# A graph attention layer: the residual x loaded in two-tile slices during the sums instead of in one transfer ahead of them

### What is the reference?

```python
h = relu(layernorm(x))
ni, nj = h[src], h[dst]
hidden = leaky_relu(ni @ ni_w.T + ni_b + nj @ nj_w.T + nj_b + edge @ e_w.T + e_b, 0.2)
logits = einsum('ehd,hd->eh', hidden.reshape(E, 8, 16), attn_proj)
scores = segment_softmax(logits, src)                 # over the edges of one source node
messages = (concat([nj, edge]) @ msg_w.T + msg_b).reshape(E, 8, 16) * scores[..., None]
agg = segment_sum(messages, src, N).reshape(N, 128)
out = x + agg @ out_w.T + out_b
```

### What was edited?

SyncE no longer issues one transfer for the 48 whole tiles of x. Its part in the 28 iterations is written out as two unrolled iterations, a loop of 24 that ends each iteration with the load of two tiles of x (256 rows, 128 KB), and a loop of the last 2. The small transfer of the rest of x stays ahead of the message loads. At the end SyncE waits for all 25 transfers of x.

```diff
@@ sums
         x_loaded = sem("x_again")
+        X0, XT = 2, 2
+        XN = pl.WHOLE_N // XT
+        assert XN * XT == pl.WHOLE_N and X0 + XN < N_IT
         x_cleared = sem("x_cleared")
...
             def _(sp):
                 rows_of = OfUnits(nc, sp, "row_s", t.unit_row, pl.E)
                 xv = t.xs[:, :].rearrange("p (t f) -> p t f", f=D)
-                sp.dma_start(xv[:, 0:pl.WHOLE_N, :], t.x[0:pl.WHOLE_N * P, :].rearrange(
-                    "(t p) f -> p t f", p=P)).then_inc(x_loaded, 16)
                 sp.wait_ge(x_cleared, 1)
                 sp.dma_start(xv[0:pl.REST_N, pl.WHOLE_N, :],
                              t.x[pl.WHOLE_N * P:pl.N, :]).then_inc(x_loaded, 16)
...
-                staggered(sp, N_IT, [(0, load)], W)
-                sp.wait_ge(x_loaded, 32)
+                def load_all(i):
+                    for u in range(W):
+                        load(i, u)
+
+                def load_x(k):
+                    sp.dma_start(t.xs[:, ds(k * (XT * D), XT * D)].rearrange("p (t f) -> p t f", f=D),
+                                 t.x[ds(k * (XT * P), XT * P), :].rearrange(
+                                     "(t p) f -> p t f", p=P)).then_inc(x_loaded, 16)
+
+                for i in range(X0):
+                    load_all(i)
+                with sp.Fori(0, XN) as k:
+                    load_all(k + X0)
+                    load_x(k)
+                with sp.Fori(X0 + XN, N_IT) as i:
+                    load_all(i)
+                sp.wait_ge(x_loaded, 16 * (XN + 1))
```

### What did one profiled run look like?

The page is one execution under the profiler, slowest core; times in us unless marked ns, Lnnn a source line. Parts: engine busy times, 40 slices in busy tenths (PEclk is TensorE's granted clock), DMA queues, the critical chain, the costliest instruction groups (busy, mean ns, idle before and its releaser), DMA issues. The chain is left out here.

```text
span 2064.5 us, 54951 instructions
## 1 busy us (share of the span) xinstructions
PE 1591.0 (77%) x14343; PEld 1278.0 (62%) x14344; DVE 1483.3 (72%) x3764; ACT 793.7 (38%) x1328; POOL 1155.0 (56%) x1711
## 2 busy tenths in 40 slices
PE   0443888888888888888888864888888854888887
PEld 0212666666666666666666654777777744777776
DVE  2984766666666666666666653888888895888887
ACT  0110334434333444443333433766667631222222
POOL 0000577777777777777777773222222214777775
PEclk9996899999999999999999996999999986999999
DMA  3120565555555555555555544666666627777773
GB/s 98 58 69 1 169 192 187 181 185 184 186 187 185 187 181 191 180 186 186 185 187 185 187 142 118 151 153 154 153 155 154 153 72 192 195 194 194 195 195 101
DMA packets 358292, 330.64 MB, mean 160 GB/s; under 512 B 36058, under 2 KB 304668, under 8 KB 358258
## 3 DMA queue, kind: packets, MB, share of 16 engines
q1 hardware_dynamic: 258402, 188.03, 34.4%
q0 software_dynamic: 37632, 112.05, 15.0%
q10 hardware_dynamic: 62224, 30.16, 5.9%
HBM read 208.06 MB, written 122.44 MB: 160 GB/s over the span
## 5 line engine op out<-in xcount | busy, mean ns | idle before, releaser
L850 POOL DMA_INDIRECT sorted_rows<-rows,place x784 | 784.1, 1000 | 250.3 <-issue 167.7
L955 PE MATMUL psum<-w_edge,feat_t 128*128 128x256 f32 x1568 | 477.9, 386 | 0.0
L900 ACT COPY rows<-psum 128x1024 f32<-128x1024 f32 x196 | 198.4, 1012 | 572.9 <-DMA sorted_rows<-rows,place 475.4
L961 PE MATMUL psum<-windows,dst_hot_t 128*128 128x256 bf16 x2352 | 395.5, 276 | 0.0
L1513 PE MATMUL psum<-wm,one_s 128*128 128x136 f32 x1792 | 268.2, 293 | 58.8 <-DVE one_s L1531 29.4
L961 PEld LDWEIGHTS psum<-windows,dst_hot_t 128*128 128x128 bf16 x2352 | 227.2, 97 | 128.1 <-issue 0.6
L1498 POOL TENSOR_TENSOR wm<-msg,wm 128x512 f32<-128x512 f32 x224 | 235.8, 1057 | 116.5 <-ACT wm L1476 60.6
L1513 PEld LDWEIGHTS psum<-wm,one_s 128*128 128x128 f32 x1792 | 225.0, 192 | 101.9 <-issue 99.0
L955 PEld LDWEIGHTS psum<-w_edge,feat_t 128*128 128x128 f32 x1568 | 236.5, 188 | 10.8
L1016 DVE TENSOR_TENSOR place<-place_f,pad_off 128x4 int32<-128x4 f32 x196 | 32.2, 164 | 289.7 <-DMA sorted_rows<-rows,place 288.2
L1172 POOL TENSOR_TENSOR rel_bf<-half,tile_base 128x4 bf16<-128x4 f32 x224 | 44.7, 199 | 317.2 <-DMA half<-sorted_rows 317.2
(11 more groups left out here) (176 smaller groups left out, 2757.0 us busy)
## 6 DMA issues: line engine op xcount, KB each, us to landing
half<-sorted_rows SPq DMA_DIRECT2D x448, 140.0 KB, 2.7
feat<-in_edge_attr SPq DMA_DIRECT2D x195, 256.0 KB
msg<-sorted_rows ACTq DMA_DIRECT2D x224, 128.0 KB, 3.5
msg<-sorted_rows SPq DMA_DIRECT2D x224, 128.0 KB, 3.4
windows<-dst_table SPq DMA_DIRECT2D x196, 128.0 KB, 2.1
sorted_rows<-rows,place POOLq DMA_INDIRECT x784
dst_table<-bm_out SPq DMA_DIRECT2D x50, 128.0 KB, 1.7
out<-node_a SPq DMA_DIRECT2D x12, 256.0 KB
```

The source lines that it names most:

```text
L850: nc.gpsimd.indirect_dma_start(out=t.rows[:, :], out_offset=bass.IndirectOffsetOnAxis(ap=place[:, u, j:j + 1], axis=0), in_=rows[:, u, j * ...
L900: nc.scalar.copy(rows_view(u), prod_view(u)).then_inc(rows_ready[u], 1)
L955: last = nc.tensor.matmul(to, feat_t[:, u % 2, j * P:(j + 1) * P], t.w_edge[:, :], start=True, stop=not near)
L961: last = nc.tensor.matmul(to, dst_hot_t[:, u % 2, j * P:(j + 1) * P], part, start=False, stop=k == 2)
```

### How long did it take before?

| | |
|---|---|
| time, median of 3 (lowest, highest) | 2065.92 us (2064.42, 2067.1) |
| the profiled execution's own time | 2066.32 us |
| its span in the profile | 2064.5 us |
| busy over the span | TensorE 1591.0 us (77%), VectorE 1483.3 (72%), GpSimd 1155.0 (56%), ScalarE 793.7 (38%) |
| 50 us of the sums, 1850 to 1900 us: busy | TensorE 44.09 us, VectorE 42.98, GpSimd 38.95, ScalarE 11.89 |
| same stretch: granted TensorE clock, DMA engines busy, rate | 1.00, 77%, 195 GB/s |
| 1700 to 1720 us: busy; DMA, rate | TensorE 0.96 us, VectorE 12.78, ScalarE 2.73, GpSimd 0; 47%, 127 GB/s |

### What was predicted before the run?

The prediction took the late message load behind x to bound the sums' start, and the ring of TensorE, VectorE and GpSimd the loop. Terms: -12.4 + 0.5 = -11.9 us, from 2065.9 to 2054.0 us, between 2050.0 and 2059.0.

### What happened to the run time?

Run time went down by 0.55%.

| | before | after |
|---|---|---|
| time, median (lowest to highest) | 2065.17 us (2063.4 to 2067.1) | 2053.79 us (2052.06 to 2054.4) |
| ratio, 95% interval | | 0.9945 [0.9933, 0.9957] |
| span of the profiled execution | 2064.5 us | 2052.6 us |
| SyncE's first message load issued | 1721.03 us | 1711.11 us |
| GpSimd's first product of the sums | 1728.75 us | 1715.24 us |

A forecast was written before the change was run, and what follows sets the result against it.

The forecast's parts named there:

- The start of the stage: At the start of the sums, TensorE starts at 1717.5 us instead of 1729.95, released by the first one-hot tile: 12.4 us earlier.
- SyncE's hold of 9.87 us: At the start of the sums, the tiny transfer behind x holds SyncE 9.87 us; first message load could go 10 us earlier.
- a landing in 3.4 us: At the start of the sums, SyncE's first message load, issued at about 1711 us, lands some 3.4 us later, about 1714.5.
- The cost of the slices: In the sums' loop, 24 slices take SyncE 0.45 to 1.15 us each, 11 to 28 in all, off the path; 0.5 charged.
- The other side: In the loop, message loads queue behind slices, putting their 28 us fully on the path: 2081.5 us; chance of slower 0.05.

### Why was the prediction right?

It said 2054.0 us, between 2050.0 and 2059.0, or 11.9 us less than before, and the kernel takes 2053.79 us, 11.4 us less than the kernel before beside it. The main cause is that the first half messages of SyncE no longer stand behind x, neither in SyncE's queue nor in the DMA engines: with the 48 tiles of x left out altogether the kernel is 12.4 us faster than before (ratio 0.9940 [0.9923, 0.9956]), and the change, with the same bytes loaded in the loop, is 11.4 us faster (0.9945 [0.9933, 0.9957]).

- **The start of the stage.** Forecast: the first message load at about 1711, GpSimd from about 1715, TensorE from 1717.5, released by the first one-hot tile, 12.4 us earlier than before. The profile shows 1711.11, 1715.24 and 1717.68, and the one-hot tile as what TensorE waited for last: 12.3 us. The step that carried it was to ask which of the other inputs of TensorE comes last once the message is early. GpSimd itself starts 13.5 us earlier; 1.2 us of that are worth nothing, since VectorE is still clearing `nodes` until 1717.0 (a memset of 5.72 us), which is now what bounds the start.
- **Hold or bytes.** The prediction told of SyncE's hold of 9.87 us and of a landing in 3.4 us, but not that both of them cost. Before, the first load took 7.7 us from its issue to GpSimd, not 3.4. The runs show two causes that overlap. With SyncE held as long (0.8 us longer, in fact) and no bytes of x moved, the kernel lost 8.8 of the 12.4 us. With the bytes moved and no first message behind them in a queue, since ScalarE issued them all, it still lost 7.6 of the 12.4. Their sum is more than the whole: by the medians, and by the length of the stage in the traces (13.0 us shorter without x, 4.4 without the bytes alone, 5.9 with ScalarE sending the first messages), curing one alone gave less than half of the gain. The Trainium skill says, in DMA: Bandwidth & Descriptors, section Issuing engines are not separate DMA queues, that transfers started by ScalarE, SyncE and GpSimd run on the same 16 DMA engines and interleave. The traces agree: before, with x in flight from SyncE's queue, a message load of ScalarE took up to 12.2 us to land, and in the changed kernel no message load took more than 4.5 us.
- **The cost of the slices.** Forecast: 0.45 to 1.15 us each on SyncE, off the path, 0.5 us charged. Each took 0.75 to 0.80 us of SyncE's time, of which the transfer's own row is 0.42 us; the waits of TensorE, ScalarE and GpSimd in 250 us of the loop are the same within 1 us, and from TensorE's first product to the output stage pass 304.8 us before and 304.2 us after. SyncE paid with its idle time: its waits for a free buffer fell from 52.8 to 33.6 us. That the slices cost nothing is shown by leaving x out: the stage then takes 312.2 us, and 312.3 with the slices.
- **The other side.** The slices' 28 us on the path, 2081.5 us, didn't come. The condition for it was that a message load behind a slice comes too late, and the runs show where that begins: one transfer of 3.1 MB behind the second iteration holds the next message load for 10.4 us and loses 9.9 of the 12.4 us again (0.9989 [0.9979, 0.9998]); three transfers of 1 MB hold for 3.2 us each and lose little or nothing (0.9951 [0.9933, 0.9968]). Loads at this place are some 5.6 us earlier than needed, an estimate from the changed kernel's timeline: SyncE's 24th load goes out at 1735.9 us, GpSimd's 24th product starts at 1744.9, and 3.4 us are the landing.
- **What the sum left out.** The spans differ by 11.9 us: 12.3 at the start and 0.5 in the loop are won, 0.9 lost in the output stage, whose instructions the change doesn't touch. Both small terms go with TensorE's granted clock, as the table in the last section shows over all kernels. The prediction knew of neither. It charged 0.5 us to the slices, which cost about 0.1 us by the traces; that its total came out within half a microsecond is partly luck.
- **Slicing and moving.** Slicing alone does little: the 24 slices put all ahead of the messages take what one transfer takes within the noise (0.9996 [0.9986, 1.0005]). Moving alone does little too: one transfer behind the second iteration gained 2.5 us. It takes both, though three slices do as well as 24.

What stays open is how the 12.4 us divide exactly: the kernel that took the first messages out of SyncE's held queue also burdened ScalarE, whose own queue stood for 3.2 us.

### What carries over to other kernels?

A large load that is needed only at the end of a stage doesn't belong ahead of the loads that feed its loop, not even on another queue: it delayed them here by its queue's hold and by its bytes, and an input of two halves waits for the slower one. Put it into the loop in pieces whose hold is shorter than the lead of the stage's own loads, and let pieces go out where the issuing engine waits anyway. To size the gain, look for the input that comes last once the load is gone, not for the length of the load.

### What did the runs show of the hardware?

- The small transfer behind the one of 3.1 MB stood for 9.87 us in SyncE's queue, though the large one itself took 0.78 us to issue; without the large one ahead the same small transfer took 0.34 us. 24 transfers of 128 KB together hold the queue for 13.3 us when nothing separates them, and 0.42 us each in the loop. The hold falls on the next transfer of the queue, here the rest of x (9.87 us) or a message load (10.44 us behind 3.1 MB, 3.22 us behind 1 MB), so the long row doesn't name the transfer that causes it.
- TensorE's granted clock rises to its higher level (2.4 GHz, 1.00) at a moment that isn't the same in equal code. In the output stage, where TensorE had been idle for 7.4 us in both kernels, it began at the lower level (1.2 GHz, 0.50) and went on as follows, before and then after (stretch and length in us; busy time and count of TensorE, weight loads, VectorE, ScalarE and GpSimd; granted clock, DMA share, GB/s):

```profile
2041.70:2043.70 2.00, 2.00 (x12) 2.00 (x13) 0.20 (x1) 0.59 (x1) 2.00 (x3) 0.62 0.00 0
2043.70:2045.70 2.00, 1.95 (x18) 1.76 (x17) 1.96 (x4) 0.75 (x2) 2.00 (x2) 1.00 0.25 72
```

```profile
2028.90:2030.90 2.00, 2.00 (x10) 2.00 (x11) 0.10 (x1) 0.58 (x1) 2.00 (x3) 0.50 0.00 0
2030.90:2032.90 2.00, 2.00 (x12) 2.00 (x11) 1.19 (x2) 0.59 (x1) 2.00 (x2) 0.52 0.21 60
2032.90:2034.90 2.00, 1.95 (x18) 1.76 (x18) 1.68 (x3) 0.59 (x1) 2.00 (x3) 1.00 0.28 78
```

The first product of the stage is at 2039.71 before and at 2026.90 after, so the stretches stand at equal distance from it, and the higher level comes one stretch later after the change. In this stage that goes with the 0.9 us lost; at the start of the sums it went the other way (the first 40 weight loads took 7.66 us before and 6.89 after) and goes with the 0.5 us won. The other kernels, whose output stage has the same instructions, bear this out. The clock is the mean granted clock in the 8 us behind TensorE's first product of the sums, and of the output; times are in us:

| kernel | clock, sums | first product to the output | clock, output | output to the end |
|---|---|---|---|---|
| before | 0.62 | 304.8 | 0.78 | 29.8 |
| x left out, SyncE's messages held back by some 11 us | 0.62 | 304.7 | 0.77 | 29.9 |
| changed | 0.72 | 304.2 | 0.63 | 30.7 |
| x left out | 0.73 | 304.1 | 0.64 | 30.7 |
| x in three slices of 1 MB in the loop | 0.79 | 303.7 | 0.67 | 30.4 |
| 24 slices, all ahead of the messages | 0.80 | 303.7 | 0.68 | 30.3 |
| x in one transfer behind the second iteration | 0.71 | (312.2) | 0.70 | 30.3 |
| as before, but ScalarE sends the messages of the first iteration | (0.50) | (307.4) | 0.77 | 29.9 |

The values in brackets hold waits for messages besides. In both stages a higher clock goes with a shorter time, in order. A shift of all later work can move a time by most of a microsecond in this way, in either direction.
